# Residual through an identity matmul, layer norms on ScalarE, scatter rows in two buffers

**Trace summary.** How to read it: one execution, slowest core, us unless ns; L and a number is a source line. 1 busy time by engine, 2 the same in 40 slices (tenths; PEclk the granted TensorE clock), 3 DMA queues, 4 the chain that set the end, 5 groups by cost and what they waited for, 6 DMA issues and landing times.

```text
span 1271.3 us, 23608 instructions
## 1 busy us (share of the span) xinstructions
PE 1033.7 (81%) x5564; PEld 859.5 (68%) x5565; DVE 750.5 (59%) x1871; ACT 549.4 (43%) x1133; POOL 451.7 (36%) x404
## 2 busy tenths in 40 slices
PE   3977996977787864536059999999999999999995
PEld 1434554644464534334059999999999999999995
DVE  2379996968797958555824444544444444444443
ACT  2356635453454533311424444444444444444442
POOL 0000044442525352443823333333333333333333
PEclk8987978787878786666579999999999999999998
DMA  3000111110202015150212333323233232333232
GB/s 97 13 13 5 33 39 48 36 52 23 64 23 64 23 52 226 47 210 17 62 38 43 45 44 44 44 42 44 42 44 44 41 44 43 44 44 44 41 45 29
DMA packets 73121, 63.43 MB, mean 50 GB/s; under 512 B 24747, under 2 KB 68727, under 8 KB 72439
## 3 DMA queue, kind: packets, MB, share of 16 engines
q0 software_dynamic: 31296, 25.68, 14.0%
q1 hardware_dynamic: 41783, 37.27, 10.0%
HBM read 30.15 MB, written 32.57 MB: 49 GB/s over the span
## 4 chain that ended last, share of the span: by engine, by line
PE 53%; DVE 13%; issue 13%; POOL 11%; ACT 5%; DMA 3%; SPq 1%; POOLq 0%; DVEq 0%; ACTq 0%
PE ps L590 19%; PE ps L614 11%; POOL slots L833 10%; PE ps L600 7%; PE ps L617 6%; DMA slots<-rows_s,posu 3%; PE ps L438 2%; DVE wkv_cols L926 2%; PE ps L574 1%; DVE wkv_cols L933 1%; PE ps L618 1%; DVE late_cols L964 1%; PE ps L576 1%; DVE late_cols L960 1%; DVE st L886 1%
## 5 line engine op out<-in xcount | busy, mean ns | idle before, releaser
L866 POOL DMA_INDIRECT out_rows<-yb,ids x132 | 206.7, 1566 | 387.1 <-DMA out_rows<-yb,ids 234.3
L833 POOL DMA_INDIRECT slots<-rows_s,posu x128 | 193.4, 1511 | 187.5 <-issue 187.5
L1206 DVE SCALAR_TENSOR_TENSOR yb<-ps,xb,y_lo 128x192 f32<-128x192 f32 x132 | 55.2, 418 | 308.2 <-ACT y_lo L798 264.8
L810 ACT ACTIVATE midt_hi<-ps 128x384 fp32r<-128x384 f32 x264 | 115.2, 489 | 231.5 <-PE ps L600 231.5
L614 PE MATMUL ps<-w_s,midt_hi 128*128 x792 | 195.5, 355 | 1.5 <-DVE yb L1206 1.5
L438 PE MATMUL ps<-mixed_cols,late_cols 128*128 128x500 f32 x336 | 156.9, 621 | 20.2 <-DVE mixed_cols L918 18.9
L438 PEld LDWEIGHTS ps<-mixed_cols,late_cols 128*128 128x128 f32 x336 | 66.6, 204 | 102.1 <-issue 84.4
L1221 DVE TENSOR_TENSOR midt_lo<-ps,midt_hi 128x384 fp32r<-128x384 f32 x264 | 133.6, 548 | 0.3 <-ACT midt_hi L810 0.3
L614 PEld LDWEIGHTS ps<-w_s,midt_hi 128*128 128x128 f32 x792 | 125.5, 189 | 4.0 <-issue 2.4
L617 PE MATMUL ps<-w_s,midt_lo 128*128 x792 | 125.5, 267 | 0.0
L617 PEld LDWEIGHTS ps<-w_s,midt_lo 128*128 128x128 f32 x792 | 125.3, 189 | 0.0
(11 more groups left out here) (179 smaller groups left out, 2026.5 us busy)
## 6 DMA issues: line engine op xcount, KB each, us to landing
xb<-slots SPq DMA_DIRECT2D x132, 98.0 KB, 2.0
out_rows<-late_cols SPq DMA_DIRECT2D x8, 750.0 KB
w_s<-in_w SPq DMA_DIRECT2D x4, 1152.0 KB, 8.6
late_cols<-in_x SPq DMA_DIRECT2D x9, 390.6 KB
w1b_hl<-in_w1b SPq DMA_DIRECT2D x4, 768.0 KB, 6.6
w1a_lo<-in_w1a SPq DMA_DIRECT2D x4, 768.0 KB, 12.0
out_rows<-yb,ids POOLq DMA_INDIRECT x132, 3.5
slots<-rows_s,posu POOLq DMA_INDIRECT x128, 4.3
```

Source lines behind the costliest of these rows:

```text
L810: act.activation(midt_hi[:, half * FC // 2:(half + 1) * FC // 2, :], ps[:, MT[half], 0:F // 2].rearrange("p (c m) -> p c m", m=128), ACT.C ...
L833: pool.indirect_dma_start(out=slots, out_offset=bass.IndirectOffsetOnAxis(posu[:, k, g:g + 1], 0), in_=xrow[:, k, g, :], in_offset=None, b ...
L866: pool.indirect_dma_start(out=out, out_offset=bass.IndirectOffsetOnAxis(ids[j % 2][:, 0:1], 0), in_=yb[j % 2][:, :], in_offset=None, bound ...
L1206: dve.scalar_tensor_tensor(yb[j % 2][:, :], ps[:, Y, C:2 * C], xb[j][:, WEIGHT:WEIGHT + 1], y_lo[:, :], ALU.mult, ALU.add).then_inc(e_y, 1)
```

**Starting point.**

- time, median of 3 runs: 1270.62 us (1269.41 to 1273.98)
- profiled execution: its time, its span: 1273.51 us, 1271.3 us
- busy share of the span: TensorE, VectorE, ScalarE, GpSimd: 81%, 59%, 43%, 36%
- `scatter` (L833): 128 indirect DMAs, GpSimd busy: 193.4 us, 1511 ns each
- last scatter landed, first block of the experts loaded: 643.6 us, 647.5 us
- chain of waits: TensorE, VectorE, issue, GpSimd, ScalarE: 53%, 13%, 13%, 11%, 5%

**Computes.**

```python
h = _L0_tok_ref(x, ...)                      # frames, DFT power, mel, log, projection
h = h + _L0_attn_ref(_layernorm(h), ...)     # time mix, k/v/r projections, WKV scan, gate, output projection
h = h + _L0_ffn_ref(_layernorm(h), ...)      # router, top 2 of 8 experts, relu MLP, weighted sum
```

**Patch.**

- `rows_s` has three buffers: the first rows alternate between two with the parity of the turn, the second rows (`SECOND`) keep one.
- The token rows `h` are multiplied by the identity into the bank in which the output projection then accumulates (`carried`). VectorE's residual add is gone: its statistics read PSUM, and ScalarE copies the sums back into `h`.
- Both normalisations, eight `tensor_scalar` (x - mean) * rstd on VectorE, are eight ScalarE activations with scale rstd and bias -mean * rstd. VectorE computes the bias, and copies the tails once ScalarE is done.
- In the programs the normalisation of O stands on ScalarE behind the logarithms of T; that of T behind the exponential "c" of R, in front of K's sigmoid. VectorE copies the tails of T behind `numerator`.

```diff
+            rows_s = sb(ctx, "rows_s", [128, 3 * G * ROWLEN])
+            xrow = rows_s[0:ROWS, :].rearrange("q (k g c) -> q k g c", k=3, g=G)
+            SECOND = 2
...
+                            after(pe, tok_act, "h3", o)
+                            def carried(g):
+                                pe.matmul(ps[0:ROWS, O_BANKS[g // 2], (g % 2) * C:(g % 2 + 1) * C], ident[0:ROWS, 0:ROWS], hslot(o, g),
+                                          start=True, stop=False)
+
+                            for g in range(0, G, 2):
+                                carried(g)
                             after(pe, wkv_vec, "z", o)
                             for n, b in enumerate(O_BANKS):
                                 for g in (2 * n, 2 * n + 1):
+                                    if g % 2:
+                                        carried(g)
...
-                                    pe.matmul(dst, z[:, s, cols], wo_s[:, 0, :], start=True, stop=False)
+                                    pe.matmul(dst, z[:, s, cols], wo_s[:, 0, :], start=False, stop=False)
...
+                    def normalise(p, dst, nw, vec, steps):
+
+                        after(act, vec, "nb", p)
+                        alone(act)
+                        for g in range(G):
+                            mm = act.activation(dst[:, g, :], hslot(p, g), ACT.Identity, scale=nw[:, 4, g:g + 1], bias=nw[:, 5, g:g + 1])
+                        mm.then_inc(steps.sem, 1)
...
+                        if O:
+                            for n, b in enumerate(O_BANKS):
+                                after(act, att_vec, f"stats{n}" if n < 3 else "stats", o)
+                                alone(act)
+                                act.activation(hslot(o, 2 * n, 2), ps[0:ROWS, b, 0:2 * C].rearrange("q (g c) -> q g c", g=2),
+                                               ACT.Copy).then_inc(att_act.sem, 1)
...
+                        if O:
+                            after(act, att_act, "h3", o)
+                            wait(act, scattered[0], 16 * G * (o - 1))
+                            normalise(o, xrow[:, par, :, HEAD:ROWLEN], nw2, att_vec, att_act)
...
                         if O:
-                            after(act, att_vec, "norm", o)
+                            after(act, att_act, "norm", o)
                             wait(act, scattered[1], 16 * G * o)
-                            act.activation(xrow[:, 1, :, HEAD:ROWLEN], xrow[:, 0, :, HEAD:ROWLEN], ACT.Copy).then_inc(att_act.sem, 1)
+                            act.activation(xrow[:, SECOND, :, HEAD:ROWLEN], xrow[:, par, :, HEAD:ROWLEN], ACT.Copy).then_inc(att_act.sem, 1)
                         if T:
                             rsqrt_seed(tok_vec, tok_act, nw1, t)
                         if R:
                             clamped_exp("c", r, b1_, 1.0, blockcols(neg_s, 2), eps_s[:, 2:3])
+                        if T:
+                            after(act, tok_act, "h3", t)
+                            normalise(t, xn, nw1, tok_vec, tok_act)
...
                         after(dve, steps, "rstd", p)
-                        for g in range(G):
-                            mm = dve.tensor_scalar(dst[:, g, 0:C], hslot(p, g), mv[:, g, 0:1], nw[:, 4, g:g + 1],
-                                                   ALU.subtract, ALU.mult)
-                        mm.then_inc(steps.sem, 1)
...
+                        dve.scalar_tensor_tensor(nw[:, 5, :], mv[:, :, 0], -1.0, nw[:, 4, :], ALU.mult, ALU.mult).then_inc(steps.sem, 1)
...
-                        if O:
-                            add_attention(o)
-                        if O:
-                            after(dve, att_vec, "h3", o)
-                            row_stats(o, st2, mv2, nw2, att_vec)
+                            row_stats(o, attended(o), st2, mv2, nw2, att_vec)
                         if K:
                             mix("k", k)
+                        if O:
+                            row_scale(o, mv2, nw2, att_vec, att_act)
+                        if K:
                             mix("r", k)
                         if R:
                             scan(r, qq, lambda: after(dve, wkv_act, "b2", r))
                         if O:
-                            wait(dve, scattered[0], 16 * G * o)
-                            row_norm(o, xrow[:, 0, :, HEAD:ROWLEN], tails2, mv2, nw2, att_vec, att_act)
+                            row_tails(o, xrow[:, par, :, HEAD:ROWLEN], tails2, att_vec, att_act)
...
                         if R:
                             denominator(r)
                             numerator(r, vs[1 - par], sig[1 - par])
+                        if T:
+                            row_tails(t, xn, tails1, tok_vec, tok_act)
+                        if R:
                             newton1(r)
...
```

More of the change, by code:

```diff
@@ L51 @@
 WEIGHT, TOKEN = 0, 1
-CONSTS = 17
+CONSTS = 18
 TABLE_STEPS = 16
@@ L135, in audio_tower @@
         tok_pe = Steps(sem("tok_pe"), "mel0 mel1 h0 h1 h2 h3 xt0 xt1 xt2")
-        tok_act = Steps(sem("tok_act"), "log0 log1 h0 h1 h2 h3 lnv rstd xt0 xt1 xt2")
-        tok_vec = Steps(sem("tok_vec"), "stats aggr var n1 n2 rstd norm tails")
+        tok_act = Steps(sem("tok_act"), "log0 log1 h0 h1 h2 h3 lnv rstd norm xt0 xt1 xt2")
+        tok_vec = Steps(sem("tok_vec"), "stats aggr var n1 n2 rstd nb tails")
         mix_pool = Steps(sem("mix_pool"), "diff")
@@ L146, in audio_tower @@
         att_pe = Steps(sem("att_pe"), "xt0 xt1 xt2 rh0 rh1 rh2 score")
-        att_vec = Steps(sem("att_vec"), "h0 h1 h2 h3 stats aggr var n1 n2 rstd norm tails")
-        att_act = Steps(sem("att_act"), "lnv rstd xt0 xt1 xt2 copy rh0 rh1 rh2 ex")
+        att_vec = Steps(sem("att_vec"), "stats0 stats1 stats2 stats aggr var n1 n2 rstd nb tails")
+        att_act = Steps(sem("att_act"), "h0 h1 h2 h3 lnv rstd norm xt0 xt1 xt2 copy rh0 rh1 rh2 ex")
         raw_k, raw_r = sem("raw_k"), sem("raw_r")
@@ L216, in audio_tower @@
             diff = take("late_cols", [128, 3, FRAMES])
-            rows_s = sb(ctx, "rows_s", [128, 2 * G * ROWLEN])
-            xrow = rows_s[0:ROWS, :].rearrange("q (k g c) -> q k g c", k=2, g=G)
+            rows_s = sb(ctx, "rows_s", [128, 3 * G * ROWLEN])
+            xrow = rows_s[0:ROWS, :].rearrange("q (k g c) -> q k g c", k=3, g=G)
+            SECOND = 2
             neg_s = sb(ctx, "neg_s", [128, 4])
@@ L231, in audio_tower @@
             mv1 = sb(ctx, "mv1", [ROWS, G, 2])
-            nw1 = sb(ctx, "nw1", [ROWS, 5, G])
+            nw1 = sb(ctx, "nw1", [ROWS, 6, G])
             st2 = sb(ctx, "st2", [ROWS, G, 6])
             mv2 = sb(ctx, "mv2", [ROWS, G, 2])
-            nw2 = sb(ctx, "nw2", [ROWS, 5, G])
+            nw2 = sb(ctx, "nw2", [ROWS, 6, G])
             rh = diff
@@ L358, in store_rows @@
                         wait(sp, rows_out, 16 * p)
-                        after(sp, att_vec, "h3", p)
+                        after(sp, att_act, "h3", p)
                         sp.dma_start(out_v[:, bass.ds(p * G, G), :], hslot(p, 0, G)).then_inc(rows_out, 16)
@@ L484, in body @@
                             if O:
-                                after(pe, att_vec, "h1", o)
+                                after(pe, att_act, "h1", o)
                             for s in range(2):
@@ L492, in body @@
                             if O:
-                                after(pe, att_vec, "h3", o)
+                                after(pe, att_act, "h3", o)
                                 after(pe, rt_vec, "pos", o - 1)
@@ L513, in body @@
                             after(pe, att_vec, "tails", o)
-                            transposes(xrow[:, 0, :, HEAD:ROWLEN], tails2, att_pe, (3, 4, 5))
+                            transposes(xrow[:, par, :, HEAD:ROWLEN], tails2, att_pe, (3, 4, 5))
                         if K:
@@ L707, in body @@
                         if T:
-                            before(act, att_vec, t - 2)
+                            after(act, att_act, "norm", t - 3)
                             wait(act, rows_out, 16 * (t - 2))
@@ L826, in _, with scatter @@
                 def _(pool):
-                    def scatter(p):
+                    def scatter(p, par):
                         pool.wait_ge(rt_vec.sem, rt_vec.at("posu", p))
@@ L834, in scatter @@
                                     out=slots, out_offset=bass.IndirectOffsetOnAxis(posu[:, k, g:g + 1], 0),
-                                    in_=xrow[:, k, g, :], in_offset=None, bounds_check=SPARE + 127,
+                                    in_=xrow[:, SECOND if k else par, g, :], in_offset=None, bounds_check=SPARE + 127,
                                     oob_is_err=True, compute_op=ALU.bypass).then_inc(scattered[k], 16)
@@ L841, in body @@
                         if O and not (isinstance(i, int) and i == 2):
-                            scatter(i - 3)
+                            scatter(i - 3, 1 - par)
                         if T:
@@ L849, in _ @@
                     each_turn(pool, body)
```

(50 more changed lines are left out.)

**After the run.** Run time went up by 2.2%.

The kernel with the change takes 1301.1 us (median of 4 runs, 1300.98 to 1302.45) against 1272.2 us (median of 4 runs, one more than in the table above, 1269.41 to 1273.98) for the kernel before: a ratio of 1.0224, 95% interval 1.020 to 1.0248, 29 us slower. The time lies above the range of the prediction, 1272 to 1290 us.

A forecast was written before the change was run, and what follows sets the result against it. Scatters, then ScalarE's copy and program order up to VectorE's Newton step, were taken to pace the steady turns; 1270.6 + 10 + 1 + 1.3 - 1.5 = 1281.4, predicted as 1281 us, range 1272 to 1290.

The forecast's parts named there:

- The four steady turns: Front-part turns paced by the previous pair's scatters; each pays an estimated 2.0 us for eight ScalarE activations before the sigmoid.
- The turns before the first scatters: Early front part: first full turn about 1 us, turn ahead of first attention 2.0, first attention turn gives back 1 to 2.
- the second half: The part of the kernel after the front part's pipeline of turns; claimed untouched by the change.
- The cost of an activation: Token normalisation on ScalarE: eight pipelined activations of 192 elements at an estimated 0.25 us each, 2.0 us.
- How many turns pay: Front part: four steady turns and the turn ahead of the first attention pay for the activations, 10 us.
- The turn with the first attention: Early front-part turn, taken as bound by VectorE; it gives back 1 to 2 us.
- the first full turn: Early front-part turn; pays about 1 us through later transposes.
- the turn ahead of the first attention: Early front-part turn; pays for the eight activations like a steady turn, 2.0 us.
- The two buffers: First rows doubled: VectorE's 6.86 us wait for eight scatters goes, but the copy's wait remains, so the end is not set.
- The end of the front part: Last turn: rank product waits for the output projection, which gets four identity matmuls at 0.32 us each, 1.3 us.

**Why the prediction was right in kind and wrong in size.**

The main cause is the token normalisation on ScalarE. Moved alone, in the kernel before, it makes it 1.0218 times as long (1.0175 to 1.0261); the whole change makes 1.0224. With it alone put back on VectorE the changed kernel took 1.0042 times as long as before. It costs because of where it stands: on VectorE it took 2.41 us beside ScalarE's exponential, and on ScalarE it is a block of 3.60 us between that exponential and the sigmoid. VectorE's first Newton step, which refines a reciprocal of the recurrence, waits for ScalarE operations behind that block. In a steady turn the time from ScalarE's copy of the second rows, which opens this part of its program, to the Newton step went from 13.60 to 17.10 us.

The forecast was 1281 us, 10.8 more than before. What failed is the size of two terms. The four steady turns were charged with 2.0 us each, 8 together, and lost 16.7, of which 14.0 lie between the copy and the Newton step. The turns before the first scatters were charged with 1.5 us together and lost 12.4.

- **Which way, and by what mechanism: right.** The forecast was slower, by eight activations in that place, with the second half untouched. The second half took 627.7 us before and 626.5 after.
- **The cost of an activation: this term was mis-sized.** The forecast took 0.25 us for one of 192 elements, 2.0 us for eight, from groups of 8 elements (0.20 us) and 500 elements (0.60 us). The block took 3.60 us, 0.45 us each, and one by itself 0.53 us. The groups it was read from had an immediate scale and bias, or none; the new ones read both for each row. There was a nearer row: the activation with a scale for each row in the second half, 128x192, takes 424 ns. The Trainium skill, page "ScalarE: Activation LUTs", section "What ACT_TABLE_LOAD costs", has 186 ns + 0.833 ns for each element for an activation with immediate scale and bias, some 93 ns more for each pointer operand, and some 93 ns of overlap back to back. For 192 elements and two pointer operands that makes an estimate of 532 ns for one and 439 ns for the pace; the trace agrees, with 532 and 450 ns.
- **How many turns pay: five were counted, six pay.** The turn with the first attention was taken to be bound by VectorE and to give back 1 to 2 us. The Newton step comes 4.0 us late in the turn ahead of it and 8.7 us late in it (158.76 to 167.50), 4.7 us more. Six blocks of 3.60 us are 21.6 us of the 29.
- **Before the first scatters: 12.4 us were lost, where some 1.5 were counted** (1 in the first full turn, 2 in the turn ahead of the first attention, and 1.5 given back). The token normalisation, moved alone in the kernel before, makes 9.4 of them (187.1 us for the first slot numbers, by which the scatters can start, against 177.7). With it back on VectorE and all else as changed, 4.9 are left. The two don't add up to 12.4, so the parts overlap. In the changed kernel TensorE starts the output projection of the first attention turn behind the late DFT, and the identity matmuls go first:

```profile
118.02 0.59 ACT L787 ACTIVATE mixed_cols<-ps 102x500 f32<-102x500 f32 x1 [1.08 <-PE ps L567]
...
118.66 2.92 PE L469 MATMUL ps<-late_cols,ident 125*125 125x192 f32 x8 [0.68 <-ACT mixed_cols L787]
121.38 0.85 PE L481 MATMUL ps<-late_cols 128*125 128x192 f32 x2
```

  These are lines of the timeline of the kernel after; before, the projection began at 116.06 us. With the residual back on VectorE the first slot numbers came 4.2 us earlier, in one profile each.
- **The two buffers: the forecast that VectorE's wait of 6.86 us was worth nothing was right**, since ScalarE's copy into the single second rows waits for the same scatters. It missed that removing the wait costs: two buffers alone made the kernel 1.0057 times as long (1.0036 to 1.0079).
- **The end of the front part: right in kind, and small.** In the last turn with a recurrence, VectorE's wait for the rank product (the last matmuls that a pair's slot numbers need) grew from 3.65 to 4.67 us, where 1.3 more were forecast. The last three turns together are only 0.3 us longer.
- **Each steady turn lost more than the block**, 4.2 us on average (16.7 in four). In the kernel after, `gated`, VectorE's operation two behind that Newton step, ran into a subtraction of GpSimd in all four steady turns and took 4.00 us in place of 1.72; before, the subtraction mostly met a short operation behind it (1.31 us in place of 0.17 in the turn shown). From Newton step to slot numbers that turn took 19.85 us against 18.99, and the four together 82.8 against 79.9. This is argued from the timelines; no run kept the two apart.
- **A second chain, not foreseen.** With the activations moved out of the way into ScalarE's wait for the scatters, the kernel stayed at 1301.2 us: the tails (the columns of the normalised rows behind the first 128, which TensorE transposes), which VectorE copied behind the recurrence, now made TensorE's rank product late, and VectorE waited up to 2.8 us for it. With the tails alone moved up it took 1299.1 us. With both moved, the four steady turns took 258.3 us against 258.9 before and 275.7 after, and the kernel 1283.9. So in the steady turns it is the place of the block and of the tails that costs, and not the work on ScalarE. Of the 11.6 us that this kernel still takes more than before, 8.1 are there at the first slot numbers, ahead of which its activations stand where the change had put them.
- **What the identity matmuls add to that second chain** no run shows by itself. From the first matmul of this stretch of TensorE's program (projection, then rank product) to its end, the four steady turns took 7.8 to 8.9 us before, 8.7 to 11.4 after, and 8.5 to 9.0 with the residual back on VectorE; TensorE's granted clock differs between these turns too.

**What to carry to other kernels.**

An engine with little busy time can still be the one that a turn waits for: before work is moved to it, find the place in its program, and ask whether the instruction behind it is waited for. Cost small instructions from a group with the same operands: with a scale and a bias for each row, an activation of 192 elements took 0.53 us, where a line through the groups of 8 and 500 elements gives an estimate of 0.35. A second buffer is worth nothing while a copy beside it waits for the same transfer. When moving one piece off the chain gives nothing back, look for the wait that has grown in its place, and undo both together before blaming the work. Read the first turns of a pipeline by themselves: 12.4 of the 29 us were lost there, before the steady turns began.

**What the runs showed of the hardware.**

A VectorE operation with two SBUF inputs that starts while GpSimd's subtraction runs waits for its end. Timelines of the kernel after, GpSimd and then VectorE:

```profile
380.77 2.86 POOL L877 TENSOR_TENSOR late_cols<-mixed_cols 128x1500 f32<-128x1500 f32 x1 [22.74 <-PE ps L558]
```

```profile
379.37 1.72 DVE L1003 SCALAR_TENSOR_TENSOR late_cols<-late_cols,wkv_cols 128x1500 f32<-128x1500 f32 x1
381.21 4.00 DVE L1008 SCALAR_TENSOR_TENSOR late_cols<-late_cols,wkv_cols 128x1500 f32<-128x1500 f32 x1
```

The subtraction ends at 383.63 us, the VectorE operation at 385.21, 1.58 us later, close to the 1.72 us that one of its kind takes undisturbed. The Trainium skill, page "SBUF — State Buffer", section "Who interferes with whom", has it that a VectorE instruction with two SBUF inputs contends with a GpSimd one that reads SBUF, and that contention for the ports they share is an exclusive lock; the trace agrees.

TensorE's clock moved with the change. In the stretch in which it computes the scores, the kernel before was granted 0.51 and the kernel after 0.97 (the columns are the stretch, its length, busy us of TensorE, weight loads, VectorE, ScalarE and GpSimd, and the clock):

```profile
353.00:359.00 6.00, 6.00 (x31) 6.00 (x31) 4.97 (x3) 3.23 (x6) 0.00 (x0) 0.51 0.00 0
```

```profile
377.00:380.50 3.50, 3.50 (x34) 3.50 (x32) 2.85 (x2) 2.96 (x6) 0.00 (x0) 0.97 0.00 0
```

These are its levels of 1.2 and 2.4 GHz. Before, TensorE was granted 1.00 from 340 us on, in matmuls and then in transposes with short pauses, and the clock fell as the scores began. After, TensorE had idled 13.07 us, the transposes that precede the scores (372.8 to 376.8 us) were granted 0.50, and the clock rose for the scores. The faster scores release GpSimd's subtraction earlier against VectorE: 3.2 us behind the start of the Newton step, in place of 5.2. That is how it comes to meet `gated`. The four steady turns of the kernel before bear this out: where the scores took 5.4 us or more (three turns) `gated` took 1.72 us, and where they took 4.1 it took 4.00. Here a faster engine made another one slower. The steady turns of the kernel with the two buffers alone show the same, scores of 3.8 to 4.4 us and `gated` at 4.00, so it is not the activations that bring it about.
